# Perceiver layer on one core: reordered attention steps, with the key squares moved to ScalarE

## The diff under test

It does these things in the attention stage. GpSimd no longer squares the keys; ScalarE squares them from PSUM right behind its copy of the same piece, and TensorE's next key piece waits for the square as well. The second key piece moves from place 3 to place 2. The sums of squares move so that the fourth falls at the end of the step and not at the start of the next; the mean of squares moves from place 0 to 1. The last of the four exponentials moves from place 6 to place 0 of the next step, and the denominators from place 0 to 1. The four splits of the next batch's context get places of their own. On the sync queue the broadcast of the reciprocal denominators goes ahead of the key-norm rows, and the load of the queries goes to the end of step h = 0; the load of the context is issued from ScalarE's queue. At place 0 TensorE projects values ahead of adding values.

```diff
-    EXPS = {3: (0, 0), 4: (1, 0), 5: (0, 1), 6: (1, 1)}
-    NE = len(EXPS)
+    EXPS = {3: (0, 0), 4: (1, 0), 6: (0, 1)}
+    LATE_EXP = (1, 1)
+    NE = len(EXPS) + 1
-    KEY_AT = {1: 0, 3: 1, 4: 2, 5: 3}
+    KEY_AT = {1: 0, 2: 1, 4: 2, 5: 3}
-    SUM_AT = {3: 0, 5: 1, 6: 2}
+    SUM_AT = {3: 0, 4: 1, 5: 2, 6: 3}
+    SPLIT_AT = {(1, 2): 0, (1, 6): 1, (2, 0): 2, (2, 1): 3}
...
         @block.sync
             def step(b, h, scores, values, project, norm):
-                if scores and not (isinstance(b, int) and b == B - 1):
-                    if h == 0:
-                        load_context(b + 1)
-                    if h == 1:
-                        load_queries(b + 1)
                 if values:
                     # store rden
+                    sp.wait_ge(rden_stored, at(b, h, -1, 16, 16))
+                    wait_from(sp, o_ready, at(b, h, -1, 1, -1))
+                    sp.dma_start(rden_b[:, hh % 2], d["rden"][...].broadcast_to([P, ROWS]))
                 if norm:
                     # store krow, four parts
-                if values:
-                    # the same three lines on rden_b stood here
-                if norm:
                     # krb from krow, two halves
...
+                if scores and h == 0 and not (isinstance(b, int) and b == B - 1):
+                    load_queries(b + 1)
...
         @block.gpsimd
-                        squares(b, h, KEY_AT[j])
                         split_keys(b, h, KEY_AT[j])
-                    if project and j in KEY_AT and next_context(b, h):
-                        split_context(b + 1, KEY_AT[j])
+                    if (h, j) in SPLIT_AT and next_context(b, h):
+                        split_context(b + 1, SPLIT_AT[h, j])
...
         @block.scalar
             def keys(b, h, g):
                 act.wait_ge(kT_ready, at(b, h, 2, NC, g + 1))
-                wait_from(act, k_squared, at(b, h, 2, NC, g - 1))
                 wait_from(act, kT_lo_ready, at(b, h, 2, NC, g - 1))
                 act.activation(kT_raw[:, g % 2, 0:z - a], kT_ps[:, 0:z - a], ACT.Copy).then_inc(kT_raw_ready, 1)
+                wait_from(act, k_summed, at(b, h, 2, NC, g - 1))
+                act.activation(k_sq[:, g % 2, 0:z - a], kT_ps[:, 0:z - a], ACT.Square).then_inc(k_squared, 1)
...
             def step(b, h, scores, values, project, norm):
+                if scores and h == 0 and not (isinstance(b, int) and b == B - 1):
+                    load_context(b + 1)
                 for j in range(NS):
                     # high part of pT
+                    if values and j == 0:
+                        exponentials(b, h, -1, *LATE_EXP)
                     if scores and j in EXPS:
-                        exponentials(b, h, *EXPS[j])
+                        exponentials(b, h, 0, *EXPS[j])
...
         @block.vector
-                    if scores and j == 0 and h == 0:
+                    if scores and j == 2 and h == 0:
                         # copy of rqb
...
                         scale_scores(b, h, *SCORES[j][0])
-                    if norm and j == 0:
-                        sum_squares(b, h, 1, NC - 1)
+                    if values and j == 1:
+                        denominators(b, h)
+                    if norm and j == 1:
+                        mean_squares(b, h)
...
                         scale_scores(b, h, *SCORES[j][1])
-                    if norm and j == 0:
-                        mean_squares(b, h)
...
                         sum_squares(b, h, 2, SUM_AT[j])
-                    if values and j == 0:
-                        denominators(b, h)
...
         @block.tensor
             def project_keys(b, h, g):
                 wait_from(pe, kT_raw_ready, at(b, h, 2, NC, g))
+                wait_from(pe, k_squared, at(b, h, 2, NC, g))
...
-                    if values:
-                        add_values(b, h, j)
-                    if project and j in VALUE_AT[h % 2]:
-                        project_values(b, h, VALUE_AT[h % 2][j])
+                    if j == 0:
+                        if project:
+                            project_values(b, h, VALUE_AT[h % 2][j])
+                        if values:
+                            add_values(b, h, j)
+                    else:
+                        if values:
+                            add_values(b, h, j)
+                        if project and j in VALUE_AT[h % 2]:
+                            project_values(b, h, VALUE_AT[h % 2][j])
                     if norm and j == 0:
                         fold_sums(b, h)
```

More of the change, by code:

```diff
@@ L530, in next_context @@
         def next_context(b, h):
-            return h == 1 and not (isinstance(b, int) and b == B - 1)
+            return not (isinstance(b, int) and b in (-1, B - 1))
         def turned(b, h, j):
@@ L564, in _ @@
             sp.dma_start(rq[:], d["rq"]).then_inc(w_loaded, 16)
[L566 to L572, removed]
             def load_queries(b):
@@ L578, in load_queries @@
                              d["qT"][bass.ds(b, 1)].rearrange("a p h s -> (a p) (h s)")).then_inc(q_loaded, 16)
-            load_context(0)
             load_queries(0)
@@ L616, in step @@
                 if norm:
+                    sp.wait_ge(k_r_turned, at(b, h, 1, 1, 1))
+                    waits_here(sp, passed)
+                    for r in range(Q32):
+                        sp.dma_start(d["krow"][bass.ds(b * KH + (h + 1), 1), :, r, :].rearrange("u t e -> (u t) e"),
+                                     k_rT[r * 32:r * 32 + NT]).then_inc(k_r_stored, 16)
                     sp.wait_ge(k_r_stored, at(b, h, 1, 16 * Q32, 16 * Q32))
@@ L664, in split_queries @@
                 pool.tensor_tensor(q_lo[:, h], q_raw[:, h], q_hi[:, h], ALU.subtract).then_inc(q_lo_ready, 1)
[L666 to L673, removed]
             def split_keys(b, h, g):
@@ L707, in _, with load_context @@
         def _(act):
+            def load_context(b):
+                wait_from(act, c_hi_ready, b * NC)
+                wait_from(act, c_lo_ready, b * NC)
+                waits_here(act, passed)
+                act.dma_start(c_raw[:], d["ctxT"][bass.ds(b, 1)].rearrange("a c p k -> (a p) c k")
+                              ).then_inc(c_loaded, 16)
+            load_context(0)
             act.wait_ge(w_loaded, 48)
@@ L710, in _, with split_context @@
                 act.activation(hi[:], raw, ACT.Copy).then_inc(w_hi_ready, 1)
-            def split_context(b, h, g):
+            def split_context(b, g):
                 a, z = CHUNKS[g]
                 act.wait_ge(c_loaded, b * 16 + 16)
-                if h == 1:
-                    act.wait_ge(kT_ready, at(b - 1, h, 2, NC, g + 1))
+                if not (isinstance(b, int) and b == 0):
+                    act.wait_ge(kT_ready, at(b - 1, 1, 2, NC, g + 1))
                     act.wait_ge(v_ready, pair_at(b - 1, 1, SLOTS_OF[g]))
@@ L726, in split_queries, with exponentials @@
                 act.activation(q_hi[:, h], q_raw[:, h], ACT.Copy).then_inc(q_hi_ready, 1)
-            def exponentials(b, h, q, half):
+            def exponentials(b, h, off, q, half):
                 a, z = HALVES[half]
[L730 to L733, removed]
+                hh = (h + off) % KH
+                act.wait_ge(shift_ready, at(b, h, off, QT, q + 1))
+                act.activation(probs[:, hh % 2, q, a:z], probs[:, hh % 2, q, a:z], ACT.Exp, bias=shift[:, q:q + 1],
+                               scale=rqb[:, hh * QT + q:hh * QT + q + 1],
+                               accum_out=den_parts[:, hh % 2, q, half:half + 1]).then_inc(exp_ready, 1)
             def keys(b, h, g):
@@ L757, in step @@
                     for g in range(NC):
-                        split_context(0, h, g)
+                        split_context(0, g)
                     for hh in range(KH):
                         split_queries(0, hh)
+                if scores and h == 0 and not (isinstance(b, int) and b == B - 1):
+                    load_context(b + 1)
                 for j in range(NS):
@@ L776, in step @@
                         values_hi(b, h, VALUE_AT[h % 2][j])
-                    if project and j in KEY_AT and next_context(b, h):
-                        split_context(b + 1, h, KEY_AT[j])
+                    if (h, j) in SPLIT_AT and next_context(b, h):
+                        split_context(b + 1, SPLIT_AT[h, j])
                 queries_after(b, h, scores, split_queries)
```

## The program it belongs to

```python
q = rms_norm((hidden_states @ Wq).reshape(B, S, 16, 128), q_norm_w)
k = rms_norm((encoder_hidden_states @ Wk).reshape(B, S_enc, 4, 128), k_norm_w)
v = (encoder_hidden_states @ Wv).reshape(B, S_enc, 4, 128)
k, v = jnp.repeat(k, 4, axis=2), jnp.repeat(v, 4, axis=2)
scores = jnp.einsum('bqhd,bkhd->bhqk', q, k) * scale
probs = jax.nn.softmax(scores, axis=-1)
out = jnp.einsum('bhqk,bkhd->bqhd', probs, v)      # then @ Wo
x = x + out                                        # a recurrent stage and an expert stage follow
```

## Where the time went without the edit

| what | before |
|---|---|
| time, median of 3 runs | 3856.8 us |
| profiled execution: time, span | 3848.3 us, 3846.5 us |
| TensorE matmul busy | 3316.2 us (86%) |
| TensorE weight load busy | 3143.2 us (82%) |
| VectorE busy | 2471.2 us (64%) |
| GpSimd busy | 1997.2 us (52%) |
| ScalarE busy | 1880.4 us (49%) |
| all DMA | 315.43 MB, mean 82 GB/s |

### Profiler output for the unedited kernel

How to read it: one execution, slowest core, us unless ns; L and a number is a source line. 1 busy time by engine, 2 the same in 40 slices (tenths; PEclk the granted TensorE clock), 3 DMA queues, 4 the chain that set the end, 5 groups by cost and what they waited for, 6 DMA issues and landing times. The chain is left out here.

```text
span 3846.5 us, 82732 instructions
## 1 busy us (share of the span) xinstructions
PE 3316.2 (86%) x22408; PEld 3143.2 (82%) x22408; DVE 2471.2 (64%) x6787; ACT 1880.4 (49%) x3584; POOL 1997.2 (52%) x1719
## 2 busy tenths in 40 slices
PE   7689999999999999999999999999999985875264
PEld 5489999989999999999999999999999984764254
DVE  7567777777777777777777777777777763554122
ACT  5445555555555555555555555555555552221132
POOL 1465555555555555555555555555555532264686
PEclk9899999999999999999999999999999997887687
DMA  3312222222222222222222222222222217230488
GB/s 122 133 65 71 70 71 78 71 76 80 70 70 70 73 76 71 75 70 70 70 72 77 71 70 70 70 70 70 75 76 70 70 50 172 64 68 12 109 197 198
DMA packets 299195, 315.43 MB, mean 82 GB/s; under 512 B 132976, under 2 KB 250608, under 8 KB 298736
## 3 DMA queue, kind: packets, MB, share of 16 engines
q1 hardware_dynamic: 282608, 296.64, 26.0%
q0 software_dynamic: 16384, 16.89, 2.5%
HBM read 261.43 MB, written 52.04 MB: 81 GB/s over the span
## 5 line engine op out<-in xcount | busy, mean ns | idle before, releaser
L672 POOL TENSOR_TENSOR attn_k_sq<-attn_kT_raw 128x416 f32<-128x416 f32 (+1 forms) x512 | 484.6, 947 | 782.7 <-ACT attn_kT_raw L742 605.3
L1006 PE MATMUL attn_o_ps<-attn_pT,attn_v_hi 128*128 128x256 f32 (+1 forms) x3328 | 653.7, 288 | 92.9 <-DVE attn_oT L852 91.4
L769 ACT ACTIVATE attn_pT<-attn_pT 128x512 fp32r<-128x512 f32 (+1 forms) x896 | 504.6, 563 | 441.3 <-PE attn_pT L989 435.0
L1006 PEld LDWEIGHTS attn_o_ps<-attn_pT,attn_v_hi 128*128 128x128 f32 (+1 forms) x3328 | 560.8, 191 | 117.0 <-DVE attn_pT L882 87.0
L867 DVE CUSTOM_DVE_ANT_0 attn_probs<-attn_s,attn_krb 128x416 f32<-128x416 f32 (+1 forms) x1024 | 576.7, 563 | 88.3 <-PE attn_s L975 83.9
L731 ACT ACTIVATE attn_probs<-attn_probs,attn_shift,attn_rqb 128x801 f32<-128x801 f32 (+1 forms) x512 | 540.3, 1055 | 146.1 <-DVE attn_shift L908 138.4
L882 DVE TENSOR_TENSOR attn_pT<-attn_pT 128x512 fp32r<-128x512 f32 (+1 forms) x896 | 570.1, 636 | 58.7 <-ACT attn_pT L769 50.2
L686 POOL TENSOR_TENSOR attn_k_r<-attn_k_ms,attn_neg_half 128x13 f32<-128x13 f32 x128 | 310.9, 2429 | 563.8 <-DVE attn_k_ms L815 563.8
L753 ACT ACTIVATE attn_v_hi<-attn_v 128x512 fp32r<-128x512 f32 (+1 forms) x448 | 253.8, 567 | 601.8 <-PE attn_v L953 593.1
L831 DVE TENSOR_TENSOR attn_v_lo<-attn_v,attn_v_hi 128x512 fp32r<-128x512 f32 (+1 forms) x448 | 291.0, 650 | 377.0 <-ACT attn_v_hi L753 375.5
L989 PE MATMUL attn_pT<-attn_ident,attn_probs 128*128 128x128 f32 (+1 forms) x3328 | 514.6, 274 | 0.0
(11 more groups left out here) (199 smaller groups left out, 6569.1 us busy)
## 6 DMA issues: line engine op xcount, KB each, us to landing
attn_krb<-scratch_krow SPq DMA_DIRECT2D x256, 416.0 KB, 5.0
attn_c_raw<-ctxT SPq DMA_DIRECT2D x32, 1602.0 KB, 7.1
scratch_qT<-query_qw SPq DMA_DIRECT2D x16, 1024.0 KB, 4.4
attn_q_raw<-scratch_qT SPq DMA_DIRECT2D x32, 512.0 KB, 3.3
attn_rden_b<-scratch_rden SPq DMA_DIRECT2D x128, 128.0 KB, 4.6
scratch_oT<-attn_oT SPq DMA_DIRECT2D x128, 128.0 KB, 1.7
rec_oT<-scratch_oT SPq DMA_DIRECT2D x32, 512.0 KB, 7.0
scratch_krow<-attn_k_rT SPq DMA_DIRECT2D x512, 1.6 KB
```

The costliest lines, as they stand in the source:

```text
L672: pool.tensor_tensor(k_sq[:, g % 2, 0:z - a], kT_raw[:, g % 2, 0:z - a], kT_raw[:, g % 2, 0:z - a], ALU.mult).then_inc(k_squared, 1)
L769: act.activation(pT[:rows, bank, 0:n, 0], pT_ps[bank][:rows, 0:n], ACT.Copy).then_inc(pT_hi_ready, 1)
L1006: last = pe.matmul(o_ps[:], v[:n, hh // 2, t, head], pT[:n, bank, i, low], start=t == 0 and n3 == 0, stop=t == NT - 1 and n3 == 2)
```

## Expected

TensorE was taken to bound the attention stage, idle at most 164 of 2730 us. Gain 164 - 32 - 20 = 112 us takes 3856.8 to about 3745 us, range 3700 to 3805.

## On the chip

Change in run time: +2.2%.

The changed kernel takes 3942.0 us (median of four runs, 3937.1 to 3949.6) where the kernel before takes 3856.9 us in the same rounds. The ratio is 1.0225, with a 95% interval of 1.0207 to 1.0243: slower. The profiled execution has a span of 3939.4 us, 92.9 us more than before.

A forecast was written before the change was run, and what follows sets the result against it.

The forecast's parts named there:

- The two waits that the change acts on: At a step's start, TensorE's waits for the output's eviction, 91.4 us, and the last sum of squares, 89.9 us, explain its idle time.
- ScalarE has room for the squares: In the attention stage, ScalarE gains 512 squares at about 491 ns, some 251 us on 1501 of 2730, 64% busy.
- The rival: Key bank held for the square stops TensorE at each piece: 251 us against 164 gained, 3944 us; slower given 0.07.
- About 1 us at the loop's boundary: VectorE's 1.8 us stop delays score evictions; TensorE waits about 1 us at the second score pair, 32 us over 32 batches.
- The broadcast for the eviction is issued earlier: At place 0, the broadcast needed to evict o_ps is issued earlier, helping remove the eviction wait; no separate size given.
- Some 20 us for new small waits on ScalarE: In the attention stage, an allowance of 20 us for new small waits on ScalarE, subtracted from the 164 us gain.
- 112 had been forecast: Net gain in the attention stage: 164 us of TensorE idle time less 32 and 20 us gives 112 us.

## Looking back

### Why the prediction was wrong

It forecast 3745 us and 88% for faster; the kernel took 3942 us.

**The main cause.** Two moves of transfers, which the forecast took to be free or helpful, put large transfers in flight where the loop over the batches turns round and VectorE stands still. One is the load of the next context (1.6 MB), issued from ScalarE's queue just ahead of that point. The other is the new order on the sync queue. It holds the key-norm rows behind a store of 1 KB that takes some 8 us to complete, so that their broadcast comes late. VectorE's stop grew from 1.8 to 5.0 us a turn, and TensorE's wait for evictions of scores from 0.4 to 110.0 us. Each move alone makes the kernel before slower, by 1.7% (the load) and 2.5% (the order); undone alone in the changed kernel, each gives back 2.1% and 1.3% of the time before. A third part costs time too: the mean of squares, moved from place 0 to place 1 of a step. With these three undone and all else kept, the kernel took 3674.0 us, 4.8% faster than before.

The shares of the three do not simply add, since each hides or uncovers another's wait. With the load and the mean undone, the order cost 128 us more, and there it was not the stop: VectorE waited 137.3 us for the key-norm row, in 103 steps. What the mean's place costs with the old order on the sync queue, or in the kernel before, no run shows.

Point by point:

- *The two waits that the change acts on go away.* Right. The wait for the output's eviction fell from 91.4 to 8.3 us, that for the last sum of squares from 89.9 to 0.5.
- *ScalarE has room for the squares, at about 491 ns each.* Right: 499 ns.
- *The rival: the key bank, held for the square, costs up to 251 us and gives 3944 us.* The time came out close to that figure by chance: this wait was 38.2 us in all, and it is still 37.0 us in the kernel that is 4.8% faster.
- *About 1 us at the loop's boundary, 32 us in all.* This is the step that failed first. It took VectorE's stop of 1.8 us as given, though the diff moves what is in flight during it. Measured, TensorE waited 110.0 us for evictions of scores, mostly there, up to 6.0 us at a time. With the context's load alone put back on the sync queue the stop was 2.7 us and the time 3862.2 us.
- *The broadcast for the eviction is issued earlier, which helps.* This did not happen. On the sync queue it still has to wait for the store of the denominators: it went out a median of 8.4 us behind that store before the change and 8.7 us after. The key-norm rows, which used to fill that time, now wait too: 922.0 us of waiting in the queue, where there had been 22.7. In the kernel with the other two parts undone, undoing this order took 3801.7 us to 3674.0.
- *Some 20 us for new small waits on ScalarE.* It missed the largest one, which is on VectorE: TensorE's fourth score piece waits for the mean of squares, 106.7 us. The kernel before has that wait in its program as well, and no time is lost to it there; at place 1 the mean stands behind an eviction of scores and the denominators. Put back alone it gave nothing (3958.0 us), since VectorE then waited 195.6 us for the late key-norm row. With the load put back too, it gave 60 us.
- *No term for the clock.* None was needed for the loss: between 300 and 3000 us TensorE was busy at the lower of its two levels, 1.2 GHz, for some 100 us in the kernel before and for some 91 us in the changed one. It is missing in the size of the gain: with the three parts undone this was some 9 us. At half the clock the same work takes twice as long, so an estimate of what the clock gave back is half of the 91 us less, some 45 us.

The gain that the forecast was after does exist. With the three parts undone the span fell by 174.2 us against the kernel before (3846.5 to 3672.3). Of this, 119.8 us are idle time of TensorE, where 112 had been forecast, and 54.4 us are shorter matmuls, for which the forecast had no term. The waits left there, 18.0 us for evictions of scores and 37.0 us for the key bank, are near the 32 and 20 us that it had allowed. So its sum was sound for the parts of the change that it priced, and failed by the three that it put at nothing or took for a help.

The stop itself comes once a batch, at the first instruction of the loop's body, and the profile names no releaser for it. The traces show what goes with it.

### What to carry to other kernels

Before a transfer is moved, look at what stands still where it will be in flight. A loop's turn is a place where an engine can be held by other traffic; here one load of 1.6 MB, moved there alone, cost 66 us in 32 batches. In a queue that issues in order, a short store whose completion is waited for needs useful issues between the store and the wait; putting its consumer straight behind it delays all that follows; here the queue stood 8.1 us a step. When the bottleneck's idle time is the gain to be had, list also the waits that are now met just in time, since they are the next to open.

### What the runs showed of the hardware

- VectorE stopped 1.8 us at each turn of the loop with little other traffic, and 2.7 to 5.0 us when the context's load, the key-norm row's broadcast or both were in flight; in the same turns between 300 and 3000 us TensorE's, ScalarE's, GpSimd's and SyncE's sequencers went on within 0.3 us of their branch in the changed kernel.
- The store of 256 denominators, 1 KB in pieces of one element, held the sync queue for 8.1 us a step, longer than the context's 1.6 MB took to land in the kernel before (7.1 us). The four stores of a key-norm row, 1.6 KB each, were waited for 2.3 us a step (269.0 / 115). The Trainium skill, in "DMA: Bandwidth & Descriptors", section "Rules for kernel authors", says that a last dimension that is not contiguous becomes one descriptor for each element. The numbers fit that; no run changed the layout of the store.
- A second issuing queue gave the load no way of its own. Moved to ScalarE's queue in the kernel before it took 7.4 us to land, as good as the 7.1 us on the sync queue; in the changed kernel, where it met the key-norm row's broadcast, it took 9.4 us, and 13.6 us two places later, where the row arrived late as well. The Trainium skill, in "DMA: Bandwidth & Descriptors", section "Issuing engines are not separate DMA queues", says that transfers run on the same 16 DMA engines and interleave whichever engine issued them; the runs agree.
